# Two expert layers: slots found by one eight-maximum per tile, weights side by side, and GpSimd waits at every fourth transfer

## Chip, core and metric

One core of one Trainium2 chip. The metric is the device time of one execution in microseconds (us): 2992.71 us, the median of 3 runs from 2982.26 to 2994.01.

## What is computed

x has 4 sequences of 1024 tokens of 128 numbers. It passes an encoder with kernel-feature attention, an expert layer, causal attention with 16 heads, and the expert layer once more. The change touches the expert layer alone (each time on a layer-normed x, its result added to x). For each token it is:

```python
logits = x @ router_w.T + expert_bias[None, :]
probs = jax.nn.sigmoid(logits)
top_w, top_idx = jax.lax.top_k(probs, TOP_K)              # 8 of 160 experts
top_w = top_w / (jnp.sum(top_w, axis=-1, keepdims=True) + 1e-09)
top_w = top_w * ROUTED_SCALE
combine = jnp.zeros((T, NUM_EXPERTS), dtype=x.dtype)
combine = combine.at[jnp.arange(T)[:, None], top_idx].set(top_w)
h1 = jax.nn.silu(jnp.einsum('th,eih->eti', x, w_gate))    # 128 -> 64
h1w = h1 * combine.T[:, :, None]
routed = jnp.einsum('eti,ehi->th', h1w, w_down)           # 64 -> 128
shared = jax.nn.silu(x @ w_gate_shared.T) @ w_down_shared.T
return (routed + shared).reshape(B, S, H)
```

## The kernel before

Function `moe` is called twice, as stage "m" and as stage "n"; names in the profile carry that prefix. The 4096 tokens are 32 tiles (TILES) of 128, in two halves (HALVES) of 16 tiles (TPH), and the router takes a half in two windows w of 8 tiles (TPB). Everything is in order on each engine, and engines meet at semaphores.

**Router, per half.** VectorE norms tiles, TensorE turns them and multiplies with the router, ScalarE takes the sigmoid, and VectorE (`choose`) finds the eight highest of each token (`top`, positions in `index`), marks them in `picked` and counts them in `before`. TensorE (`ranks`) multiplies `picked` with the triangular `earlier` to give, for each token and expert, how many earlier tokens took that expert. VectorE (`plan`) decides from the counts where experts with over 128 tokens overflow to. Each expert has one tile of 128 slots of its own (40 static groups of four), and 128 further tiles (32 dynamic groups of four) belong to whoever needs them; which expert a dynamic tile serves is known only at run time (`tile_expert`). `find_places` gives each token its eight slots: line 1199 does so with one instruction for each token column and k (compare `column` with the k-th index, multiply by the rank, sum), 32 in a row for CHUNK = 4 tiles, then some integer steps, and then `placed` goes up.

**Scatter.** GpSimd (line 935) waits for `placed` of a chunk and writes each tile's rows of `xn` to `slots_in` in HBM, one indirect DMA for each k: 128 transfers of 128 rows of 512 bytes per half. It goes through half 0 and then half 1 without a stop. When both are in, it waits for the stores of a half's experts (`stored`) and gathers that half's results (line 945) with 128 transfers of the same size, a tile's eight into a ring of RING = 4 tiles; before tile t it waits until tile t-4 has been summed (`added`).

**Experts, per half.** SyncE waits for all scatters of the half (`scattered`), then loads groups of 512 rows (256 KB, line 900, DEEP = 4 ahead) and stores results (line 905). TensorE turns the rows (line 1023), multiplies with the gate weights (`up`, line 1034) and the down weights (`down`, line 1045); ScalarE copies and applies silu. There are 72 groups, static and dynamic in turn (nine groups of a round hold four dynamic ones). Static groups read weights from `wg` [128, 160, 64] and `wd` [128, 160, 128], which lie in on-chip memory, `wd` twice (once in each half of the partitions). For dynamic groups VectorE copies four experts' weights to `up_w` and `down_w` (lines 1259 and 1260) up to STAGED = 8 dynamic groups ahead.

**Sum.** VectorE (`combine`, lines 1267 to 1271) waits until a tile's eight gathers have landed, multiplies them with `w8` and adds them to x. In half 1 its program is: stage the weights of dynamic group d; after each odd d from STAGED on, sum tile (d - STAGED) // 2. So a tile that has not landed holds up the staging behind it.

Of the kernel before, what the change touches and what calls it, by code (L numbers as in the profile page):

```python
# [8 lines left out]
I32 = mybir.dt.int32  # L9
# [47 lines left out]
STAGED = 8  # L57
RING = 4
CHUNK = 4
# [755 lines left out]
def moe(nc, stage, G, W):  # L815
# [3 lines left out]
    with Memory(nc, stage) as m:  # L819
# [3 lines left out]
        wg = m.sbuf("wg", [P, EXPERTS, INTER])  # L823
        wd = m.sbuf("wd", [P, EXPERTS, DM])
        xn = m.sbuf("xn", [P, TILES, DM])
        x = G.x[:].rearrange("p b t d -> p (b t) d")
        with Region(nc, stage) as r:
# [18 lines left out]
            junk = r.sbuf("junk", [P, TOPK, EXPERTS], BF16)  # L846
            owner = r.sbuf("owner", [P, 1])
            slot = r.sbuf("slot", [P, CHUNK, TOPK])
            slot_i, low = r.sbuf("slot_i", [P, CHUNK, TOPK], I32), r.sbuf("low", [P, CHUNK, TOPK], I32)
# [3 lines left out]
        with Region(nc, stage) as e:  # L853
            rows = e.sbuf("rows", [P, DEEP, GROUP, DM])
            xT = e.sbuf("xT", [P, 2, HALF])
            up_w = e.sbuf("up_w", [P, STAGED, GROUP, INTER])
            down_w = e.sbuf("down_w", [P, STAGED, GROUP // 2, DM])
# [14 lines left out]
        made, xn_ready, turned, xnT_ready, logits_done, logits_taken, probs_ready, picked_ready, counted, plan_ready = (m.sem(n) for n in (  # L872
            "made", "xn_ready", "turned", "xnT_ready", "logits_done", "logits_taken", "probs_ready", "picked_ready", "counted",
# [13 lines left out]
        def _(sp):  # L887
# [4 lines left out]
            sp.dma_start(wg[:], W["w_gateT"]).then_inc(wg_landed, 16)  # L892
            for i in range(2):
                sp.dma_start(wd[i * INTER:(i + 1) * INTER, :, :], W["w_downT"]).then_inc(wd_landed, 16)
# [29 lines left out]
        def _(pool):  # L924
# [5 lines left out]
                                    pattern=[[1, P]], channel_multiplier=-1).then_inc(made, 1)  # L930

            for t in range(TILES):
                pool.wait_ge(placed, t // CHUNK + 1)
                for k in range(TOPK):
                    nc.gpsimd.indirect_dma_start(G.slots_in[t // TPH], bass.IndirectOffsetOnAxis(place[:, t, k:k + 1], 0),  # L935
                                                 xn[:, t, :], None).then_inc(scattered[t // TPH], 16)
            pool.wait_ge(scattered[1], 16 * TPH * TOPK)
            for t in range(TILES):
# [5 lines left out]
                for k in range(TOPK):  # L944
                    nc.gpsimd.indirect_dma_start(got[:, t % RING, k, :], None, G.slots_out[t // TPH],  # L945
# [3 lines left out]
        def _(pe):  # L949
# [23 lines left out]
            def ranks(h, w):  # L973
                to = ps_lo[:].rearrange("p a (b e) -> p (a b) e", b=2)
                if w:
                    pe.wait_ge(rank_taken, 2 * h + 1)
                for t in range(TPB):
                    nc.tensor.matmul(to[:, t, 0:EXPERTS], earlier[:], picked[:, w * TPB + t, :], start=True, stop=False)
                    last = nc.tensor.matmul(to[:, t, 0:EXPERTS], ones_bf[:], before[:, w * TPB + t, :], start=False, stop=True)
# [21 lines left out]
            pe.wait_ge(made, 2)  # L1001
# [857 lines left out]
```

## Time and profile before

| | us |
|---|---|
| median of 3 runs | 2992.71 (2982.26 to 2994.01) |
| the profiled execution | 3000.57 |
| its span, first to last instruction | 2998.8 |
| TensorE busy | 1897.7 (63%) |
| VectorE busy | 1786.1 (60%) |
| GpSimd busy | 1295.3 (43%) |
| ScalarE busy | 1117.8 (37%) |

The second expert layer begins at about 2242 us and ends at 2987 us; the first takes a like part in the middle of the program. GpSimd's spans are those of its indirect DMA instructions (each writes the descriptors of one transfer); what follows each of them is the transfer itself, which shows only where someone waits for it. An idle time is put down to what ended it; "issue" means that nothing the profile shows was waited for.

### The profile page before, as it was taken

The numbers are of one execution on the slowest core, as the hardware profiler recorded it, in microseconds if no ns is written. First come the engines' busy times: TensorE is split into PE (matmuls) and PEld (weight loads), VectorE is DVE, ScalarE is ACT, GpSimd is POOL, SyncE is SP. The second block draws the span as 40 slices with busy tenths as digits, with TensorE's granted clock in tenths as the row PEclk, the third lists the DMA queues.
The fourth block names the chain that finished last, engine by engine and source line by source line (L and its number), as shares of the span: only waits on it lengthen the run. The fifth ranks groups of instructions, "written<-read, shape, count | busy, mean of one in ns | idle before, by whom it ended". The sixth has DMA issues, their size and how long they took to land. (4 is left out here: it accounts for less than half of the span.)

```text
span 2998.8 us, 45609 instructions
## 1 busy us (share of the span) xinstructions
PE 1897.7 (63%) x13711; PEld 1144.5 (38%) x13711; DVE 1786.1 (60%) x5251; ACT 1117.8 (37%) x2082; POOL 1295.3 (43%) x1306
## 2 busy tenths in 40 slices
PE   5888897975322288884006998989982228888400
PEld 3345555563212166553003444444421115656300
DVE  5657566567787832463347776767738773346333
ACT  1234343423111067563002565656651106766400
POOL 0213222223427777776750111111111777777675
PEclk9999898987755589897557898989985558989855
DMA  6800000000081189785216011111008118978522
GB/s 234 340 1 1 0 0 0 0 0 12 30 197 52 50 268 287 251 285 169 52 41 179 18 34 34 34 34 34 17 22 204 51 49 261 287 247 280 185 52 70
DMA packets 151156, 326.95 MB, mean 109 GB/s; under 512 B 30948, under 2 KB 40548, under 8 KB 145556
## 3 DMA queue, kind: packets, MB, share of 16 engines
q1 hardware_dynamic: 118166, 257.12, 27.5%
q0 software_dynamic: 32768, 67.17, 7.6%
q8 instruction: 104, 1.70, 0.2%
q14 instruction: 118, 0.96, 0.1%
HBM read 166.40 MB, written 157.38 MB: 108 GB/s over the span
## 5 line engine op out<-in xcount | busy, mean ns | idle before, releaser
L1712 DVE TENSOR_REDUCE b_peak<-b_psM 128x1 f32<-128x512 f32 (+3 forms) x768 | 377.4, 549 | 121.0 <-PE b_psM L1575 90.7
L1693 ACT ACTIVATE b_pT<-b_psE 128x512 f32<-128x512 f32 (+3 forms) x768 | 324.0, 494 | 250.3 <-PE b_psE L1588 247.9
L935 POOL DMA_INDIRECT slots_in<-n_xn,n_place x256 | 251.3, 982 | 148.9 <-issue 85.7
L935 POOL DMA_INDIRECT slots_in<-m_xn,m_place x256 | 248.9, 972 | 147.3 <-issue 84.9
L945 POOL DMA_INDIRECT n_xn<-slots_out,n_place x256 | 251.5, 982 | 87.3 <-issue 76.5
L945 POOL DMA_INDIRECT m_xn<-slots_out,m_place x256 | 249.2, 974 | 89.3 <-issue 76.8
L1546 POOL TENSOR_SCALAR_AFFINE_SELECT b_pT<-b_pT 128x512 f32<-128x512 f32 x128 | 81.6, 637 | 454.4 <-ACT b_pT L1693 454.4
L1570 PE MATMUL b_psM<-b_kS,b_qS 72*128 72x512 bf16 (+3 forms) x640 | 211.0, 344 | 35.4 <-DMA b_kS<-k_parts 20.9
L1588 PE MATMUL b_psE<-b_qS,b_kS 75*128 75x512 bf16 (+3 forms) x768 | 210.6, 344 | 21.5 <-issue 13.7
L1600 PE MATMUL b_psV<-b_pT,b_vb 128*32 128x512 f32 (+3 forms) x1536 | 172.0, 521 | 8.3 <-POOL b_pT L1546 8.0
L1259 DVE COPY n_up_w<-n_wg 128x64 f32 x256 | 54.8, 215 | 167.8 <-PE n_psY L1045 158.7
L1259 DVE COPY m_up_w<-m_wg 128x64 f32 x256 | 53.9, 211 | 166.7 <-PE m_psY L1045 157.5
L353 POOL TENSOR_TENSOR a_prod<-a_qe,a_ksum 128x1024 f32<-128x1024 f32 x32 | 74.8, 2347 | 144.7 <-ACT a_ksum L530 92.9
L1023 PE MATMUL n_psX<-g_ident,n_rows 128*128 128x128 f32 x576 | 99.6, 298 | 47.2 <-DMA n_rows<-slots_in 45.7
L1023 PE MATMUL m_psX<-g_ident,m_rows 128*128 128x128 f32 x576 | 99.7, 298 | 43.7 <-DMA m_rows<-slots_in 42.5
L190 PE MATMUL b_ps<-g_ident,bn_xn 128*128 128x128 f32 x32 | 6.9, 368 | 185.8 <-DVE bn_xn L178 185.8
L1570 PEld LDWEIGHTS b_psM<-b_kS,b_qS 72*128 72x128 bf16 x640 | 63.5, 101 | 153.8 <-DVE b_peak L1712 116.7
L1267 DVE TENSOR_TENSOR n_xn<-n_xn,n_w 128x1024 f32<-128x1024 f32 x32 | 39.4, 1231 | 134.8 <-DMA n_xn<-slots_out,n_place 134.4
L1575 PE MATMUL b_psM<-b_mask_q,b_ident_bf 128*128 128x128 bf16 x512 | 119.3, 233 | 0.0
L1267 DVE TENSOR_TENSOR m_xn<-m_xn,m_w 128x1024 f32<-128x1024 f32 x32 | 39.3, 1228 | 134.0 <-DMA m_xn<-slots_out,m_place 133.6
L1573 PE MATMUL b_psM<-b_kS,b_qS 72*128 72x128 bf16 x512 | 118.5, 231 | 0.0
L1084 ACT ACTIVATE n_xT<-n_psX 128x512 f32<-128x512 f32 x144 | 86.0, 597 | 87.2 <-PE n_psX L1023 87.2
(346 smaller groups left out, 4609.5 us busy)
## 6 DMA issues: line engine op xcount, KB each, us to landing
slots_in<-a_zeros SPq DMA_DIRECT2D x36, 1024.0 KB, 26.9
m_rows<-slots_in SPq DMA_DIRECT2D x144, 256.0 KB
slots_out<-m_y SPq DMA_DIRECT2D x144, 256.0 KB
n_rows<-slots_in SPq DMA_DIRECT2D x144, 256.0 KB
slots_out<-n_y SPq DMA_DIRECT2D x144, 256.0 KB
m_wd<-in_w_downT SPq DMA_DIRECT2D x2, 5120.0 KB, 54.1
n_wd<-in_w_downT SPq DMA_DIRECT2D x2, 5120.0 KB, 53.3
b_qS<-q_parts SPq DMA_DIRECT2D x48, 192.0 KB
```

The lines of the kernel that those rows point to most:

```text
L935: nc.gpsimd.indirect_dma_start(G.slots_in[t // TPH], bass.IndirectOffsetOnAxis(place[:, t, k:k + 1], 0), xn[:, t, :], None).then_inc(scatt ...
L945: nc.gpsimd.indirect_dma_start(got[:, t % RING, k, :], None, G.slots_out[t // TPH], bass.IndirectOffsetOnAxis(place[:, t, k:k + 1], 0)).th ...
L1023: last = nc.tensor.transpose(psX[:, n % 2, j * P:(j + 1) * P], rows[:, n % DEEP, j, :], G.ident[:])
L1084: nc.scalar.activation(xT[:, n % 2, :], psX[:, n % 2, :], ACT.Copy).then_inc(xT_ready, 1)
L1259: nc.vector.tensor_copy(up_w[:, d % STAGED, j, :], wg[:].rearrange("p e i -> p (e i)")[:, bass.ds(e[j] * INTER, INTER)])
L1570: last = nc.tensor.matmul(psM[:, bank, 0:edge], qS[0:STACK, g, h, qt * P:(qt + 1) * P], kS[0:STACK, g, h, kh * HALF:kh * HALF + edge], sta ...
L1573: nc.tensor.matmul(psM[:, bank, edge:n], qS[0:STACK, g, h, qt * P:(qt + 1) * P], kS[0:STACK, g, h, kh * HALF + edge:kh * HALF + n], start= ...
L1575: last = nc.tensor.matmul(psM[:, bank, edge:n], ident_bf[:], mask_q[:], start=False, stop=True)
L1588: nc.tensor.matmul(psE[:, j % BANKS, q0:HALF], kS[0:STACK + 3, g, h, kt * P:(kt + 1) * P], qS[0:STACK + 3, g, h, half * HALF + q0:(half + ...
L1600: last = nc.tensor.matmul(psV[32 * h:32 * h + 32, half, q0:HALF], vb[:, kt, g * HG + h, :], pT[:, e % KEPT, h, q0:HALF], start=(kt == 0), ...
L1693: nc.scalar.activation(pT[:, e % KEPT, h, q0:HALF], psE[:, j % BANKS, q0:HALF], ACT.Exp, scale=SCALE).then_inc(e_taken, 1)
L1712: nc.vector.reduce_max(to, psM[:, bank, 0:size], AX.X).then_inc(m_taken, 1)
```

## The change

- `find_places` no longer looks up ranks for each of the eight picks. The triangular matrix gets 32768 (PICKED) on its diagonal, so that each of a token's eight experts has a value over 32768, and a third small product adds the expert's number over 256 (`share`). One eight-maximum per tile of these keys then gives all eight, with slot and expert in one number, which integer steps on 64 columns take apart. `placed` goes up once for 8 tiles instead of once for 4.
- The eight come in the order of these keys and not of the scores, so `order_weights` brings the weights `w8` into that order.
- `wg` and `wd` become one tensor `wgd` [128, 160, 192], each expert's gate and down weights side by side, and a dynamic expert's weights are one copy of 192 columns on all partitions. STAGED goes from 8 to 4.
- GpSimd waits before every fourth transfer until all that it has issued before have landed: in the scatter of half 1 and in the gather of half 0, where experts run beside it. The scatter of half 0 and the gather of half 1 have no such waits.

```diff
@@ -54,9 +54,12 @@
...
-STAGED = 8
+STAGED = 4
+BURST = 4
 RING = 4
-CHUNK = 4
+PICKED = 32768.0
+LATER_SLOTS = float(P * (EXPERTS - 1))
+PER_EXPERT = 256.0
@@ -820,8 +823,7 @@
...
-        wg = m.sbuf("wg", [P, EXPERTS, INTER])
-        wd = m.sbuf("wd", [P, EXPERTS, DM])
+        wgd = m.sbuf("wgd", [P, EXPERTS, INTER + DM])
@@ -889,9 +891,9 @@
...
-            sp.dma_start(wg[:], W["w_gateT"]).then_inc(wg_landed, 16)
+            sp.dma_start(wgd[:, :, 0:INTER], W["w_gateT"]).then_inc(wg_landed, 16)
             for i in range(2):
-                sp.dma_start(wd[i * INTER:(i + 1) * INTER, :, :], W["w_downT"]).then_inc(wd_landed, 16)
+                sp.dma_start(wgd[i * INTER:(i + 1) * INTER, :, INTER:], W["w_downT"]).then_inc(wd_landed, 16)
@@ -928,10 +930,15 @@
...
+            pool.wait_ge(made, 2)
+            nc.gpsimd.affine_select(out=earlier[:], in_=earlier[:], compare_op=ALU.not_equal, fill=PICKED, base=0,
+                                    pattern=[[1, P]], channel_multiplier=-1).then_inc(made, 1)
 
             for t in range(TILES):
-                pool.wait_ge(placed, t // CHUNK + 1)
+                pool.wait_ge(placed, t // TPB + 1)
                 for k in range(TOPK):
+                    if t >= TPH and t + k > TPH and k % BURST == 0:
+                        pool.wait_ge(scattered[1], 16 * (TOPK * (t - TPH) + k))
                     nc.gpsimd.indirect_dma_start(G.slots_in[t // TPH], bass.IndirectOffsetOnAxis(place[:, t, k:k + 1], 0),
                                                  xn[:, t, :], None).then_inc(scattered[t // TPH], 16)
             pool.wait_ge(scattered[1], 16 * TPH * TOPK)
@@ -942,6 +949,11 @@
                 if t >= RING:
                     pool.wait_ge(added, t - RING + 1)
                 for k in range(TOPK):
+                    if t < TPH and k:
+                        if k % BURST == 0:
+                            pool.wait_ge(gathered[t % RING], 16 * (TOPK * (t // RING) + k))
+                    elif 0 < t < TPH:
+                        pool.wait_ge(gathered[(t - 1) % RING], 16 * TOPK * ((t - 1) // RING + 1))
                     nc.gpsimd.indirect_dma_start(got[:, t % RING, k, :], None, G.slots_out[t // TPH],
                                                  bass.IndirectOffsetOnAxis(place[:, t, k:k + 1], 0)).then_inc(gathered[t % RING], 16)
@@ -971,12 +983,14 @@
...
                 for t in range(TPB):
                     nc.tensor.matmul(to[:, t, 0:EXPERTS], earlier[:], picked[:, w * TPB + t, :], start=True, stop=False)
-                    last = nc.tensor.matmul(to[:, t, 0:EXPERTS], ones_bf[:], before[:, w * TPB + t, :], start=False, stop=True)
+                    nc.tensor.matmul(to[:, t, 0:EXPERTS], ones_bf[:], before[:, w * TPB + t, :], start=False, stop=False)
+                    last = nc.tensor.matmul(to[:, t, 0:EXPERTS], ones_bf[0:1, :], share[:], start=False, stop=True)
                 last.then_inc(ranked, 1)
@@ -1030,7 +1044,7 @@
...
-                    w = up_w[:, d % STAGED, j, :] if d is not None else wg[:, GROUP * g + j, :]
+                    w = (staged_w[:, d % STAGED, j, :] if d is not None else wgd[:, GROUP * g + j, :])[:, 0:INTER]
@@ -1041,7 +1055,7 @@
...
-                    w = down_w[part, d % STAGED, j // 2, :] if d is not None else wd[part, GROUP * g + j, :]
+                    w = (staged_w[part, d % STAGED, j, :] if d is not None else wgd[part, GROUP * g + j, :])[:, INTER:]
@@ -1177,40 +1191,57 @@
...
-                nc.vector.tensor_tensor(delta[:], delta[:], column[:], ALU.subtract)
+                nc.vector.tensor_scalar(delta[:], delta[:], float(P), None, ALU.mult)
                 nc.vector.tensor_scalar(owner[:], owner[:], float(EXPERTS - 1), None, ALU.min).then_inc(owner_ready, 1)
                 nc.vector.drain()
-                nc.vector.tensor_scalar(delta[:], delta[:], float(P), float(P * (EXPERTS - 1)), ALU.mult, ALU.add)
-                nc.vector.drain()
 
             def find_places(h, w):
+
+
                 dve.wait_ge(ranked, 2 * h + w + 1)
-                over, rank = logits[:, w, :, :], probs[:, w, :, :]
+                over, key = logits[:, w, :, :], probs[:, w, :, :]
                 within = ps_lo[:].rearrange("p a (b e) -> p (a b) e", b=2)[:, :, 0:EXPERTS]
-                nc.vector.scalar_tensor_tensor(over, within, float(P), delta[:].unsqueeze(1).to_broadcast([P, TPB, EXPERTS]),
+                nc.vector.scalar_tensor_tensor(over, within, PICKED + P, delta[:].unsqueeze(1).to_broadcast([P, TPB, EXPERTS]),
                                                ALU.is_ge, ALU.mult)
                 nc.vector.drain()
-                nc.vector.tensor_tensor(rank, within, over, ALU.add).then_inc(rank_taken, 1)
-                nc.vector.drain()
-                for t0 in range(0, TPB, CHUNK):
-                    ix = index[:, w * TPB + t0:w * TPB + t0 + CHUNK, :]
-                    for t in range(CHUNK):
-                        for k in range(TOPK):
-                            nc.vector.scalar_tensor_tensor(junk[:, k, :], column[:], ix[:, t, k:k + 1], rank[:, t0 + t, :],
-                                                           ALU.is_equal, ALU.mult, accum_out=slot[:, t, k:k + 1])
-                        nc.vector.drain()
-                    nc.vector.scalar_tensor_tensor(slot_i[:], ix, float(P), slot[:], ALU.mult, ALU.add)
-                    nc.vector.drain()
-                    t1 = h * TPH + w * TPB + t0
-                    to = place[:, t1:t1 + CHUNK, :]
-                    nc.vector.tensor_scalar(low[:], slot_i[:], P - 1, 2, ALU.bitwise_and, ALU.logical_shift_left)
-                    nc.vector.tensor_scalar(to, slot_i[:], 7, 3, ALU.logical_shift_right, ALU.bitwise_and)
-                    nc.vector.drain()
-                    nc.vector.tensor_scalar(slot_i[:], slot_i[:], ~(GROUP_SLOTS - 1), None, ALU.bitwise_and)
-                    nc.vector.tensor_tensor(to, to, low[:], ALU.bitwise_or)
-                    nc.vector.drain()
-                    nc.vector.tensor_tensor(to, to, slot_i[:], ALU.bitwise_or).then_inc(placed, 1)
-                    nc.vector.drain()
+                nc.vector.tensor_tensor(key, within, over, ALU.add).then_inc(rank_taken, 1)
+                nc.vector.drain()
+                for t in range(TPB):
+                    nc.vector.max(keys[:, t, :], probs[:, w, t, :])
+                nc.vector.drain()
+                t0 = h * TPH + w * TPB
+                to = place[:, t0:t0 + TPB, :]
+                nc.vector.tensor_scalar(key_i[:], keys[:], PER_EXPERT, -PICKED * PER_EXPERT, ALU.mult, ALU.add)
+                nc.vector.drain()
+                nc.vector.tensor_scalar(slot_i[:], key_i[:], 8, None, ALU.logical_shift_right)
+                nc.vector.tensor_scalar(expert_i[:], key_i[:], 255, None, ALU.bitwise_and)
+                nc.vector.drain()
+                nc.vector.tensor_scalar(low[:], slot_i[:], float(P), LATER_SLOTS, ALU.is_ge, ALU.mult)
+                nc.vector.tensor_scalar(to, expert_i[:], float(P), None, ALU.mult)
+                nc.vector.drain()
+                nc.vector.tensor_tensor(to, to, low[:], ALU.max)
+                nc.vector.drain()
+                nc.vector.tensor_tensor(slot_i[:], slot_i[:], to, ALU.add)
+                nc.vector.drain()
+                nc.vector.tensor_scalar(low[:], slot_i[:], P - 1, 2, ALU.bitwise_and, ALU.logical_shift_left)
+                nc.vector.tensor_scalar(to, slot_i[:], 7, 3, ALU.logical_shift_right, ALU.bitwise_and)
+                nc.vector.drain()
+                nc.vector.tensor_scalar(slot_i[:], slot_i[:], ~(GROUP_SLOTS - 1), None, ALU.bitwise_and)
+                nc.vector.tensor_tensor(to, to, low[:], ALU.bitwise_or)
+                nc.vector.drain()
+                nc.vector.tensor_tensor(to, to, slot_i[:], ALU.bitwise_or).then_inc(placed, 1)
+
+            def order_weights(h, w):
+
+                t0 = h * TPH + w * TPB
+                by_score = index[:, w * TPB:(w + 1) * TPB, :].unsqueeze(2).to_broadcast([P, TPB, TOPK, TOPK])
+                weights = w8[:, t0:t0 + TPB, :]
+                nc.vector.tensor_tensor(same[:], expert_i[:].unsqueeze(3).to_broadcast([P, TPB, TOPK, TOPK]), by_score, ALU.is_equal)
+                nc.vector.drain()
+                nc.vector.tensor_tensor(same[:], same[:], weights.unsqueeze(2).to_broadcast([P, TPB, TOPK, TOPK]), ALU.mult)
+                nc.vector.drain()
+                nc.vector.reduce_sum(weights, same[:], AX.X)
+                nc.vector.drain()
 
@@ -1225,9 +1256,10 @@
...
+            nc.vector.tensor_scalar(share[:], column[0:1, :], 1.0 / PER_EXPERT, None, ALU.mult).then_inc(share_ready, 1)
@@ -1240,6 +1272,7 @@
                     find_places(h, w)
                     if w == 0:
                         write_owners(h)
+                    order_weights(h, w)
                 add_shared(h)
@@ -1255,10 +1288,8 @@
...
                 for j in range(GROUP):
-                    part = slice(INTER * (j % 2), INTER * (j % 2 + 1))
-                    nc.vector.tensor_copy(up_w[:, d % STAGED, j, :], wg[:].rearrange("p e i -> p (e i)")[:, bass.ds(e[j] * INTER, INTER)])
-                    last = nc.vector.tensor_copy(down_w[part, d % STAGED, j // 2, :],
-                                                 wd[part, :, :].rearrange("p e d -> p (e d)")[:, bass.ds(e[j] * DM, DM)])
+                    last = nc.vector.tensor_copy(staged_w[:, d % STAGED, j, :],
+                                                 wgd[:].rearrange("p e i -> p (e i)")[:, bass.ds(e[j] * (INTER + DM), INTER + DM)])
                 last.then_inc(staged, 1)
```

GpSimd in the first expert layer, in the gather of half 0, before. The row after `DMA` is destination <- source; names in "waits" are those under which a semaphore was first made, so that those of an earlier stage stand here for the `stored` ones:

```order
L945 DMA m_xn<-slots_out,m_place 128x128 [waits a2_qsT_ready,a2_qT_done,a2_ao_done,a2_qs_ready,a2_kv_out]
L945 DMA m_xn<-slots_out,m_place 128x128 x31
L945 DMA m_xn<-slots_out,m_place 128x128 [waits m_added]
L945 DMA m_xn<-slots_out,m_place 128x128 x7
L945 DMA m_xn<-slots_out,m_place 128x128 [waits m_added]
```

And after:

```order
L957 DMA m_xn<-slots_out,m_place 128x128 [waits a2_ao_done,a2_qsT_ready,a2_ao_taken,a2_qT_done,a2_sums_spread]
L957 DMA m_xn<-slots_out,m_place 128x128 x3
L957 DMA m_xn<-slots_out,m_place 128x128 [waits m_gathered0]
L957 DMA m_xn<-slots_out,m_place 128x128 x3
L957 DMA m_xn<-slots_out,m_place 128x128 [waits m_gathered0]
L957 DMA m_xn<-slots_out,m_place 128x128 x3
L957 DMA m_xn<-slots_out,m_place 128x128 [waits m_gathered1]
```

32 transfers in a row have become groups of four, each behind a wait for the one before it.

VectorE in the second expert layer, from the plan's end to the first slot numbers of a half, before:

```order
L1180 TENSOR_TENSOR n_delta<-n_delta,n_column 128x160
L1181 TENSOR_SCALAR n_owner<-n_owner 128x1
L1183 TENSOR_SCALAR n_delta<-n_delta 128x160
L1190 SCALAR_TENSOR_TENSOR n_logits<-n_ps_lo,n_delta 128x1280
L1193 TENSOR_TENSOR n_probs<-n_ps_lo,n_logits 128x1280
L1199 SCALAR_TENSOR_TENSOR n_junk,n_slot<-n_column,n_index,n_probs 128x160 x32
L1202 SCALAR_TENSOR_TENSOR n_slot_i<-n_index,n_slot 128x32
L1206 TENSOR_SCALAR n_low<-n_slot_i 128x32
L1207 TENSOR_SCALAR n_place<-n_slot_i 128x32
L1209 TENSOR_SCALAR n_slot_i<-n_slot_i 128x32
L1210 TENSOR_TENSOR n_place<-n_place,n_low 128x32
L1212 TENSOR_TENSOR n_place<-n_place,n_slot_i 128x32
```

And after, from the eight-maximum on (the two steps on 1280 columns ahead of it have stayed):

```order
L1210 MAX n_keys<-n_probs 128x8 x8
L1214 TENSOR_SCALAR n_key_i<-n_keys 128x64
L1216 TENSOR_SCALAR n_slot_i<-n_key_i 128x64
L1217 TENSOR_SCALAR n_expert_i<-n_key_i 128x64
L1219 TENSOR_SCALAR n_low<-n_slot_i 128x64
L1220 TENSOR_SCALAR n_place<-n_expert_i 128x64
L1222 TENSOR_TENSOR n_place<-n_place,n_low 128x64
L1224 ISA n_slot_i<-n_slot_i,n_place 128x128
L1226 TENSOR_SCALAR n_low<-n_slot_i 128x64
L1227 TENSOR_SCALAR n_place<-n_slot_i 128x64
L1229 TENSOR_SCALAR n_slot_i<-n_slot_i 128x64
L1230 TENSOR_TENSOR n_place<-n_place,n_low 128x64
```

32 look-ups and six steps for four tiles have become 8 maxima and twelve steps for eight tiles.

## Rows read from the trace of the kernel before

**Rows 1.** Windows by stage, second expert layer: us, each engine's busy (instructions), clock, DMA share, GB/s

```profile
2306.00:2476.00 170.00, 37.61 (x151) 24.91 (x151) 135.19 (x723) 11.04 (x14) 127.79 (x129) 0.54 0.15 51
2476.00:2642.00 166.00, 143.90 (x1440) 102.14 (x1440) 55.07 (x301) 112.76 (x215) 122.38 (x127) 0.94 0.86 274
2646.00:2816.00 170.00, 143.75 (x1420) 101.52 (x1422) 87.43 (x237) 111.75 (x213) 129.14 (x128) 0.94 0.84 269
2821.00:2985.00 164.00, 0.00 (x0) 0.00 (x0) 52.11 (x46) 0.00 (x0) 122.19 (x128) 0.50 0.20 51
```

Engines in order: PE, PEld, DVE (VectorE), ACT (ScalarE), POOL (GpSimd).

**Rows 2.** Waits of GpSimd, second expert layer: us in total, times, longest

```profile
POOL n_xn L945 <- DMA slots_out<-n_y: 7.4, 1, 7.4
```

**Rows 3.** Timeline, end of half 0's scatter: start, us, engine; SP is SyncE

```profile
2473.73 0.97 POOL L935 DMA_INDIRECT slots_in<-n_xn,n_place  x1 [0.30 <-issue]
...
2476.11 4.20 SPq L900 DMA_DIRECT2D n_rows<-slots_in  x5
```

**Rows 4.** Timeline, end of half 1's scatter: first layer, then second layer

```profile
1212.45 0.96 POOL L935 DMA_INDIRECT slots_in<-m_xn,m_place  x1 [0.30 <-issue]
...
1216.55 4.20 SPq L900 DMA_DIRECT2D m_rows<-slots_in  x5
...
1218.56 0.98 POOL L945 DMA_INDIRECT m_xn<-slots_out,m_place  x1 [5.15 <-DMA slots_out<-m_y]
...
2642.48 0.97 POOL L935 DMA_INDIRECT slots_in<-n_xn,n_place  x1 [0.30 <-issue]
2645.87 0.99 POOL L945 DMA_INDIRECT n_xn<-slots_out,n_place  x1 [2.42 <-DMA slots_in<-n_xn,n_place]
```

**Rows 5.** Timeline, gathers and the sums that wait for them; first layer's last wait first

```profile
1391.06 0.94 POOL L945 DMA_INDIRECT m_xn<-slots_out,m_place  x1 [6.72 <-DMA slots_out<-m_y]
...
2780.85 0.95 POOL L945 DMA_INDIRECT n_xn<-slots_out,n_place  x1 [0.30 <-issue]
...
2785.27 1.23 DVE L1267 TENSOR_TENSOR n_xn<-n_xn,n_w 128x1024 f32<-128x1024 f32 x1 [3.30 <-DMA n_xn<-slots_out,n_place]
...
2791.40 0.95 POOL L945 DMA_INDIRECT n_xn<-slots_out,n_place  x1 [0.30 <-issue]
...
2795.11 1.23 DVE L1267 TENSOR_TENSOR n_xn<-n_xn,n_w 128x1024 f32<-128x1024 f32 x1 [6.24 <-DMA n_xn<-slots_out,n_place]
...
2830.11 0.95 POOL L945 DMA_INDIRECT n_xn<-slots_out,n_place  x1 [0.30 <-issue]
...
2832.72 1.23 DVE L1267 TENSOR_TENSOR n_xn<-n_xn,n_w 128x1024 f32<-128x1024 f32 x1 [13.07 <-DMA n_xn<-slots_out,n_place]
```

**Rows 6.** Timeline of VectorE, router of the second layer, and GpSimd's first scatter

```profile
2262.18 1.66 DVE L1139 MAX8 n_top<-n_probs 128x8 f32<-128x160 f32 x7
...
2290.23 0.32 DVE L1180 TENSOR_TENSOR n_delta<-n_delta,n_column 128x160 f32<-128x160 f32 x1
...
2291.39 1.49 DVE L1190 SCALAR_TENSOR_TENSOR n_logits<-n_ps_lo,n_delta 128x1280 f32<-128x1280 f32 x1
...
2294.55 0.39 DVE L1199 SCALAR_TENSOR_TENSOR n_junk<-n_column,n_index,n_probs 128x160 bf16<-128x160 f32 x1
...
2305.01 0.19 DVE L1202 SCALAR_TENSOR_TENSOR n_slot_i<-n_index,n_slot 128x32 int32<-128x32 f32 x1
...
2305.97 0.19 DVE L1212 TENSOR_TENSOR n_place<-n_place,n_slot_i 128x32 int32<-128x32 int32 x1
...
2306.44 1.12 POOL L935 DMA_INDIRECT slots_in<-n_xn,n_place  x1 [63.20 <-DVE n_place L1212]
```

**Rows 7.** Waits of TensorE, both expert stretches of the second layer

```profile
PE n_psX L1023 <- DMA n_rows<-slots_in: 45.7, 50, 6.2
```

**Rows 8.** DMA issues of n_wd with landing, and the page's line on the output

```profile
L894 SPq DMA_DIRECT2D n_wd<-in_w_downT x2: 654/688/723, 2244.9 to 2245.6; - x2
...
DMA to landing us min/median/max: 41.2/53.3/65.5
...
out_x<-g_x SPq DMA_DIRECT2D x1, 2048.0 KB, 8.7
```

More of the change, by code:

```diff
@@ L845, in moe @@
             ends = r.sbuf("ends", [P, 2, EXPERTS])
-            junk = r.sbuf("junk", [P, TOPK, EXPERTS], BF16)
+            share = r.sbuf("share", [1, EXPERTS], BF16)
             owner = r.sbuf("owner", [P, 1])
-            slot = r.sbuf("slot", [P, CHUNK, TOPK])
-            slot_i, low = r.sbuf("slot_i", [P, CHUNK, TOPK], I32), r.sbuf("low", [P, CHUNK, TOPK], I32)
+            keys = r.sbuf("keys", [P, TPB, TOPK])
+            key_i, expert_i, slot_i, low = (r.sbuf(n, [P, TPB, TOPK], I32) for n in ("key_i", "expert_i", "slot_i", "low"))
+            same = r.sbuf("same", [P, TPB, TOPK, TOPK])
             hs = r.sbuf("hs", [INTER, HALF])
@@ L855, in moe @@
             xT = e.sbuf("xT", [P, 2, HALF])
-            up_w = e.sbuf("up_w", [P, STAGED, GROUP, INTER])
-            down_w = e.sbuf("down_w", [P, STAGED, GROUP // 2, DM])
+            staged_w = e.sbuf("staged_w", [P, STAGED, GROUP, INTER + DM])
             hT = e.sbuf("hT", [P, 2, GROUP // 2, P])
@@ L871, in moe @@
             "router_landed", "shared_landed", "wg_landed", "wd_landed"))
-        made, xn_ready, turned, xnT_ready, logits_done, logits_taken, probs_ready, picked_ready, counted, plan_ready = (m.sem(n) for n in (
-            "made", "xn_ready", "turned", "xnT_ready", "logits_done", "logits_taken", "probs_ready", "picked_ready", "counted",
+        made, share_ready, xn_ready, turned, xnT_ready, logits_done, logits_taken, probs_ready, picked_ready, counted, plan_ready = (m.sem(n) for n in (
+            "made", "share_ready", "xn_ready", "turned", "xnT_ready", "logits_done", "logits_taken", "probs_ready", "picked_ready", "counted",
             "plan_ready"))
@@ L973, in ranks @@
             def ranks(h, w):
+                pe.wait_ge(share_ready, 1)
                 to = ps_lo[:].rearrange("p a (b e) -> p (a b) e", b=2)
@@ L999, in shared @@
                     last.then_inc(shared_done, 1)
-            pe.wait_ge(made, 2)
+            pe.wait_ge(made, 3)
             pe.wait_ge(router_landed, 32)
@@ L1227, in _ @@
             norm(0)
-            dve.wait_ge(made, 2)
+            dve.wait_ge(made, 1)
             dve.wait_ge(router_landed, 32)
             nc.vector.tensor_copy(number_f[:], number[:])
+            nc.vector.tensor_scalar(share[:], column[0:1, :], 1.0 / PER_EXPERT, None, ALU.mult).then_inc(share_ready, 1)
             for h in range(HALVES):
```

## The prediction

> **What bounds the kernel now.** I began with the chain that ended last, because it names the engine whose work sets the end: in the second expert layer (stage n) it runs over GpSimd's scatters (line 935) and gathers (line 945). The windows by stage [rows 1] say why. The layer has four stretches of 164 to 170 us: GpSimd scatters half 0; experts of half 0 run while GpSimd scatters half 1; experts of half 1 run while it gathers half 0; it gathers half 1 alone. In all four it has 127 to 129 instructions and is busy 122 to 129 us. TensorE is as busy as it gets (144 us) in the middle two alone. So two works of nearly the same length stand side by side there, and I looked up who waits for whom at their ends. GpSimd's waits there are one of 63.2 us for the first slot numbers [rows 6] and one of 7.4 us for the last stores of experts of half 1 [rows 2]; nearly all else is "issue". In the first layer it also waits for the stores of half 0: its last scatter starts at 1212.45 and its first gather at 1218.56, against 2642.48 and 2645.87 in the second [rows 4], so experts were 2.7 us later than scatters there. GpSimd is therefore the bound nearly everywhere, with 2.7 and 7 us of cover at two places. Its own rhythm is 0.97 us busy and 0.30 us "issue": 1.27 us a scatter [rows 3], 0.95 and 0.30, 1.25 us, a gather [rows 5].
>
> **Waits on every fourth landing.** In half 1's scatter GpSimd now stops before transfers 4, 8, ... 124 of 128 until all issued ones have landed: 31 waits. In half 0's gather it stops at the middle and at the start of each tile but the first: 31 again. Behind the waiting instruction stand all its later transfers, and for those wait SyncE's loads of half 1 (all scatters of that half), VectorE's sum of a tile and, in order behind it on VectorE, the staging of weights. What a wait costs is the time from the start of the last transfer to GpSimd's next start, less the rhythm.
> - With nothing beside it: half 0's last scatter (the 128th) starts at 2473.73 and SyncE, which waits for it, loads at 2476.11, so 2.38 us [rows 3]. A gather starts at 2830.11 and VectorE, which waits for it, at 2832.72, 2.61 us [rows 5]. GpSimd itself takes up a finished wait quickly: slot numbers end at 2305.97 + 0.19 = 2306.16 and it starts at 2306.44 [rows 6], 0.28 us later, where the engines above have their own reaction already in their number; I add 0.2. That is 2.6 - 1.27 = 1.3 us a scatter and 2.8 - 1.25 = 1.55 a gather. The scatter at 2642.48, with a last store in flight, took 3.39 us to the next start [rows 4], or 2.1 of cost: the upper bound of this kind. I take 1.5 for both.
> - Beside experts: scatter 1212.45 to SyncE's load at 1216.55 is 4.10 us [rows 4]; gathers 2780.85 to 2785.27 and 2791.40 to 2795.11 are 4.42 and 3.71 us, mean 4.07 [rows 5]. With 0.2 more, 4.3 - 1.27 = 3.0 us a wait.
>
> *Scatter.* Four transfers beside experts take 3 x 1.27 + 4.3 = 8.1 us. Experts of half 0 took 166 us [rows 1]; thinned, I say 160. That is 20 waits at 3.0 and 11 at 1.5: 60 + 16.5 = **76.5 us**, none of it covered in the second layer, all but 2.7 us in the first.
>
> *Gather.* A tile is eight gathers, 10.1 us before. Experts do two staged groups in 4.5 groups, 166 / 72 x 4.5 = 10.4 us. VectorE sums tile t behind the staging of group 2t+5 (2t+9 before), so staging cannot run far ahead of gathers, and experts are slowed to the gathers' pace of some 15 us a tile. They are then active for about 10.4 in 15 us, so I price 26 waits at 0.65 x 3.0 + 0.35 x 1.5 = 2.5 us and 5, after experts have run out, at 1.5: 65 + 7.5 = **72.5 us**. The 7.4 us of waiting for stores (6.7 in the first layer [rows 5]) become 0.3: experts need tile 12 or 13 at the latest and end before tile 15. So 7.1 and 6.4 us go back.
>
> The Trainium skill's "DMA: Bandwidth & Descriptors", section "Anatomy of one DMA — SWDGE (gpsimd) path", gives 2.0 us plus bytes over 436e3, an estimate of 2.15 us for 64 KB, and says that it is mostly completion latency. The trace agrees where nothing runs beside (2.38 and 2.61 us with the reaction) and disagrees beside experts (4.1). By the page alone all waits would be light ones, which is the first rival.
>
> The same page, section "Queues, rings and completion order", says that each DMA engine takes turns between queues that have work. By it, a software queue empty for part of the time lets loads of rows pass faster. What that could bring is in TensorE's waits for rows: 45.7 us in 50 of them over both halves [rows 7]. It shortens the experts, and those are no longer what ends last.
>
> **Slots by one maximum.** Before: line 1199, 32 instructions per four tiles, from 2294.55 to 2305.01, then four drained steps to 2306.16 [rows 6]: 11.6 us until GpSimd may start. After: eight maxima of 160 (1.66 us for 7, so 1.9) and eight drained steps on 64 elements; four on 32 took 1.15, so 8 x 0.35 = 2.8, with one maximum, one of integer addition in another form whose price no row has, which I bound by the other steps. Together 4.8: 6.8 us less. The plan loses one drained step between 2290.23 and 2291.39 [rows 6], about 0.8. The third product in the ranks (8 small ones) runs while VectorE plans. In all **7.5 us** a layer, at the head of GpSimd's chain. The other 224 instructions per layer of that line lie beside scatters, and so does the new sorting of weights: both are covered by 170 us of scatter of half 0, on whose start alone they bear.
>
> **Weights side by side.** One copy of 192 instead of copies of 64 and 128: VectorE is busy 55 us of 166 in the stage [rows 1], nothing. But the loads now fall into pieces of 256 and 512 B in the on-chip memory. Before, the last had landed 65.5 us after its issue at 2245.6 [rows 8], at 2311; they are needed at 2476. The output's 2 MB goes in 4096 pieces of 512 B in 8.7 us [rows 8]; at that rate 20480 pieces of the down weights and, priced the same each, 20480 of the gate weights take 43.5 us each, 87 in all: 145 us of cover left. The skill's same page, section "Specifications", asks for 512 B or more, below which a write is read first. Doubling the 256 B part by it makes 130 us, still under cover. Fewer staging buffers (4 for 8) still reach nine groups ahead, 20 us, against 1.3 us of copies.
>
> **Sum**, against the profiled execution (span 2998.8, time 3000.57): second layer 76.5 + 72.5 - 7.1 - 7.5 = +134.4; first 76.5 + 72.5 - 6.4 - 2.7 - 7.5 = +132.4. 3000.6 + 267 = 3267. The median shown is 7.9 us below the profiled execution: **3260 us**.
>
> **Rivals.**
> - *Landings stay light*, since bursts leave the queue empty: 31 x 1.3 + 31 x 1.55 = 88 a layer, less 14.6: 2 x 74 - 2.7 = +145, **3137 us**. For it: only 4 transfers are ever in flight. Against it: experts' own loads and stores fill 0.86 of the DMA time [rows 1], 50 of 274 GB/s being scatters.
> - *All waits heavy* (experts keep the queues full to the end, or the waits add time of their own): 62 x 3.0 = 186, less 14.6 and 2.7: +340; with 3.4 a wait, as the 0.6 us between SyncE's and GpSimd's answers would allow, +390: **3330 to 3380 us**.
> - *Staging, not gathers, sets the end of experts of half 1*: each stop of VectorE then delays stores, and GpSimd waits again at tile 16. One tile's worth is 15 us, so +10 to +30 a layer: **3300 us**, in the range.
> - *The other side, faster.* If a landing came before GpSimd reaches its wait, a wait would cost nothing and only the slots' gain would be left: 2 x 7.5, **2978 us**. It decides below 15 / 124 = 0.12 us a wait. Two rows of 2.4 and 2.6 us against a rhythm of 1.27 stand against it; only landings that are counted late in the trace could bring it.
> - *Weights land late*: it begins at 232 us for the loads, 2.7 times my price, and shifts the experts, not the scatters of half 1: under +50 us on top.
>
> **Chances.** Forecast (3200 to 3330) 0.55; light 0.17; heavy 0.2; weights or staging beyond it 0.05; faster or no change 0.03. The range, 3150 to 3375, leaves out part of the light and heavy ends and the last. A measurement here tells about 0.5% (15 us) from no change: faster 0.02, same 0.01, slower 0.97.
>
> **What the profile after would show.** GpSimd's idle time before lines 942 and 957 put down to DMA, 31 times each in the middle stretches, with some 3 us each; the stretch of half 1's scatter near 245 us and of half 0's gather near 240, the first and last unchanged; the first scatter 7.5 us sooner after the start of the layer; no wait for stores; experts of half 1 stretched, of half 0 not. It is wrong if the idle times are near 1.5 (light) or none, or if TensorE waits for weights at the first groups.

## The result and the profile after

The changed kernel takes 3270.84 us (median of 8 runs, 3268.11 to 3276.24) against 2994.44 us of the kernel before in the same comparison: 1.0923 times as long, 95% interval 1.0904 to 1.0943. 3260 us was forecast, within 3150 to 3375. The profiled execution took 3285.86 us, 15 more than the median; its span is 3284.1 us.

The windows by stage of the second expert layer after, as [rows 1] (scatter of half 1 beside experts; the same without them; gather of half 0 with experts; their end; the last gathers of half 0, then those of half 1):

```profile
2608.00:2768.00 160.00, 139.78 (x1405) 99.47 (x1406) 25.15 (x124) 110.82 (x211) 77.64 (x80) 0.94 0.83 264
2768.00:2850.00 82.00, 3.01 (x36) 2.26 (x35) 1.03 (x4) 2.82 (x6) 46.28 (x48) 0.55 0.15 51
2851.00:3062.00 211.00, 152.48 (x1356) 109.34 (x1356) 64.90 (x142) 107.33 (x204) 105.86 (x105) 0.82 0.65 203
3062.00:3090.00 28.00, 9.36 (x84) 6.89 (x84) 7.06 (x13) 6.27 (x12) 14.76 (x16) 0.64 0.33 103
3090.00:3268.00 178.00, 0.00 (x0) 0.00 (x0) 57.80 (x51) 0.00 (x0) 132.88 (x137) 0.50 0.20 51
```

Experts of half 0 are done after 162 us (166 before), and then TensorE stands for 83 us while GpSimd scatters alone. Experts of half 1 are stretched to 221 us. GpSimd's waits and busy spans, from the lines of its scatters and gathers (engine idle before them until, us, times; then first and last start):

```profile
L942 POOL DMA_INDIRECT slots_in<-n_xn,n_place x256: 965/971/1438, 2440.4 to 2849.3; - x128
its engine sat idle before it (us, times) until:
  issue: 147.6, 448
  DMA slots_in<-m_xn,m_place: 87.1, 31
  DMA slots_in<-n_xn,n_place: 86.0, 31
  DVE m_place L1232: 54.9, 1
  DVE n_place L1232: 54.5, 1
...
L957 POOL DMA_INDIRECT n_xn<-slots_out,n_place x256: 948/955/2008, 2851.8 to 3267.0; - x128
...
  DMA m_xn<-slots_out,m_place: 94.7, 31
  DMA n_xn<-slots_out,n_place: 93.3, 31
  DMA slots_in<-n_xn,n_place: 1.5, 1
```

31 waits a stretch, named with the DMA they wait for; what answers [rows 2], the wait for stores, is gone. By places of the second layer: the wait for slot numbers fell from 63.2 [rows 6] to 54.5 us (in the first layer from 62.5 to 54.9); from SyncE's first load of half 0 to the first gather it was 169.8 us and is 242.9, +73; from the first to the last gather it was 335.4 us and is 415.2, +80. The first layer has +72 and +80. These four make 305 us; the span has grown by 285, since the slots gave back 8.7 and 7.5 us and the rest is small differences elsewhere.

### The profile page after: what moved, and what is told of

It reads as the page before. It is cut to its first block and busy times, and to the rows that moved or that the text cites. A ratio compares the mean times of both kernels' runs of the same rounds, so it can differ in the third digit from the quotient of the medians.

```text
span 3284.1 us, 43793 instructions
## 1 busy us (share of the span) xinstructions
PE 1954.5 (60%) x13775; PEld 1173.4 (36%) x13775; DVE 1575.2 (48%) x3801; ACT 1117.7 (34%) x2082; POOL 1296.5 (39%) x1308
## 3 DMA queue, kind: packets, MB, share of 16 engines
q0 software_dynamic: 32768, 67.17, 7.2%
## 5 line engine op out<-in xcount | busy, mean ns | idle before, releaser
L1724 ACT ACTIVATE b_pT<-b_psE 128x512 f32<-128x512 f32 (+3 forms) x768 | 324.1, 494 | 245.3 <-PE b_psE L1619 242.9
L942 POOL DMA_INDIRECT slots_in<-m_xn,m_place x256 | 248.8, 972 | 215.8 <-DMA slots_in<-m_xn,m_place 87.1
L957 POOL DMA_INDIRECT n_xn<-slots_out,n_place x256 | 253.5, 990 | 164.2 <-DMA n_xn<-slots_out,n_place 93.3
L1619 PE MATMUL b_psE<-b_qS,b_kS 75*128 75x512 bf16 (+3 forms) x768 | 208.9, 341 | 21.5 <-issue 11.9
L1037 PE MATMUL n_psX<-g_ident,n_rows 128*128 128x128 f32 x576 | 105.6, 311 | 170.3 <-DMA n_rows<-slots_in 169.8
L1291 DVE COPY m_staged_w<-m_wgd 128x192 f32 x256 | 55.0, 276 | 301.0 <-PE m_psY L1059 295.9
L1291 DVE COPY n_staged_w<-n_wgd 128x192 f32 x256 | 54.1, 274 | 300.0 <-PE n_psY L1059 292.4
L1098 ACT ACTIVATE m_xT<-m_psX 128x512 f32<-128x512 f32 x144 | 86.0, 597 | 214.8 <-PE m_psX L1037 214.8
L1037 PEld LDWEIGHTS m_psX<-g_ident,m_rows 128*128 128x128 f32 x576 | 67.6, 153 | 201.9 <-DMA m_rows<-slots_in 117.5
L1037 PEld LDWEIGHTS n_psX<-g_ident,n_rows 128*128 128x128 f32 x576 | 67.6, 153 | 201.7 <-DMA n_rows<-slots_in 116.1
```

The lines of the kernel that those rows point to most:

```text
L1037: last = nc.tensor.transpose(psX[:, n % 2, j * P:(j + 1) * P], rows[:, n % DEEP, j, :], G.ident[:])
L1098: nc.scalar.activation(xT[:, n % 2, :], psX[:, n % 2, :], ACT.Copy).then_inc(xT_ready, 1)
L1291: last = nc.vector.tensor_copy(staged_w[:, d % STAGED, j, :], wgd[:].rearrange("p e i -> p (e i)")[:, bass.ds(e[j] * (INTER + DM), INTER + ...
L1619: nc.tensor.matmul(psE[:, j % BANKS, q0:HALF], kS[0:STACK + 3, g, h, kt * P:(kt + 1) * P], qS[0:STACK + 3, g, h, half * HALF + q0:(half + ...
L1724: nc.scalar.activation(pT[:, e % KEPT, h, q0:HALF], psE[:, j % BANKS, q0:HALF], ACT.Exp, scale=SCALE).then_inc(e_taken, 1)
```

## The experiments

Ratios are to the kernel before on the same chip. It took 2986 to 2990 us there, but 2994 in the comparison above, from which the expectations start; so medians of different rows are best compared by their ratios, and up to 9 us of a miss can be this difference.

| kernel | median us | before | ratio (95%) |
|---|---|---|---|
| e1 no waits | 2968.19 | 2986.16 | 0.9937 (0.9922 to 0.9952) |
| e2 waits only | 3286.46 | 2986.16 | 1.1007 (1.0989 to 1.1025) |
| e3 slots only | 2967.79 | 2986.16 | 0.9929 (0.9916 to 0.9942) |
| e4 weights only | 2983.41 | 2986.16 | 0.9991 (0.9978 to 1.0004) |
| e5 scatter waits | 3114.90 | 2985.91 | 1.0429 (1.0407 to 1.0452) |
| e6 gather waits | 3116.06 | 2985.91 | 1.0442 (1.0422 to 1.0463) |
| e7 every eighth | 3119.03 | 2985.91 | 1.0447 (1.0424 to 1.0469) |
| e8 eight buffers | 3266.19 | 2985.91 | 1.0936 (1.0913 to 1.0959) |
| e9 moved waits | 3201.45 | 2987.25 | 1.0715 (1.0687 to 1.0743) |
| e10 lagged waits | 2965.01 | 2987.25 | 0.9918 (0.9895 to 0.9940) |
| e11 one wait | 3252.25 | 2989.56 | 1.0879 (1.0848 to 1.0910) |

### The parts one by one (e1 to e4)

The changed kernel less its waits:

```diff
-                    if t >= TPH and t + k > TPH and k % BURST == 0:
-                        pool.wait_ge(scattered[1], 16 * (TOPK * (t - TPH) + k))
...
-                    if t < TPH and k:
-                        if k % BURST == 0:
-                            pool.wait_ge(gathered[t % RING], 16 * (TOPK * (t // RING) + k))
-                    elif 0 < t < TPH:
-                        pool.wait_ge(gathered[(t - 1) % RING], 16 * TOPK * ((t - 1) // RING + 1))
```

> The changed kernel without its 62 waits on landings per expert layer; slots and weights stay as changed. Theory (GpSimd's chain plus exposed landings is the whole slowdown): the median of before, 2994, less what the slots give, 8.3 us + 1.1 us a layer by the two profiles (first scatter 55.8 us after the layer's first GpSimd instruction, before 64.1): 2977 us. Rival (the weights' new layout and four staging buffers carry part of the loss): over 2994, up to 3050, with TensorE waiting for weights in the first groups or for staged ones.

The kernel before plus those lines and BURST = 4:

> The kernel before with the waits alone. Theory: the whole loss is in them, and the slots' gain is missing: 3271 + 17 = 3288 us. Rival (layout and staging share the loss): under 3250. With eight staging buffers here, a third reading (four buffers make the waits worse) would also give less than 3271.

The first kernel with `wgd` and `staged_w` turned back into `wg`, `wd`, `up_w`, `down_w`, and STAGED = 8:

> The kernel before with the new way to the slots alone (no waits, weights and eight staging buffers as before). Theory: 2994 - 17 = 2977 us, the same as without waits, since the layout lies under cover. Rival (earlier scatters meet the same experts and stores, which then end later than GpSimd): 2985 to 2994.

The kernel before with `wgd`, `staged_w` and STAGED = 4 alone:

> The kernel before with the weights side by side and four staging buffers alone. Theory: weights land long before they are needed and VectorE has room: 2994 us, within 5 us. Rival (256-byte pieces land late, or four buffers hold the experts back): 3000 to 3050 us.

Without waits the kernel is 18 us faster than before, the waits alone on the kernel before make it 300 us slower, the slots alone give 18 us, the weights alone nothing that can be told (0.9991, the interval holds 1). So the three parts add up (300 - 18 - 3 = 279, and 276 were measured), and the whole slowdown is the waits'. The rival for e3, that earlier scatters would only wait longer for experts, fell: the wait for slot numbers is 54.5 us there, and those for stores and for the last scatter are 4.2 and 1.5 us, where they were 7.4 and 2.4 (in the first layer the stores are waited for 11.2 us at one place, before 11.9 at two). The rows of e3's GpSimd, waits by cause:

```profile
POOL slots_in L942 <- DVE n_place L1227: 54.5, 1, 54.5
...
POOL n_xn L952 <- DMA slots_out<-n_y: 4.2, 1, 4.2
POOL n_xn L952 <- DMA slots_in<-n_xn,n_place: 1.5, 1, 1.5
```

### The two stretches, the number of waits, the staging (e5 to e8)

e5 keeps only the scatter's two lines of the diff above, e6 only the gather's five:

> The changed kernel with the 31 waits of half 1's scatter alone. Theory: the second layer's stretch grew from 169.8 to 242.9 us, 73 us, the first layer's by 2.7 less: 2977 + 144 = 3121 us. Rival (the two kinds of wait share a cost, as by experts that end later in either case): the two single kernels' losses add up to over 310 us instead of 294.

> The changed kernel with the 31 waits of half 0's gather alone. Theory: the stretch grew from 175.4 to 255.3 us, 80 us a layer, here 5 less in the first: 2977 + 155 = 3132 us. The same rival as for the scatter waits alone.

By the ratios the losses against e1 are 0.0492 and 0.0505, or 147 and 151 us, together 298, where both at once have 0.0986, or 294 us. So they add up within their intervals, and the rival (over 310 us) fell. The gather's was expected dearer than it was (3132 against 3116); half of that is the lower start; the stretch of 255.3 us that it starts from is 253.2 by the transfers' starts, and the rest agrees with the idle time behind gathers, 188 us over both layers in the changed kernel's profile and 177 in e6's.

```diff
-BURST = 4
+BURST = 8
```

> The changed kernel with BURST = 8: 15 waits in each stretch, all at a tile's start. Theory: some 12 heavy waits of 3.1 us and 3 light ones of 1.7 in the scatter, 42 us; in the gather the waits at a tile's start were the cheap ones (1.6 us beyond the rhythm), 15 of them less 7 us of cover, 20 us; 2977 + 2 x 62 = 3100 us. If only the count of waits matters: half of 294, 3124 us. Rival (what costs is that only four transfers are in flight, not the landing of the last): with eight in flight nearly all is gone, under 3020 us.

Half the waits, half the loss: 151 us. The rival fell: by it nearly all of the loss should have gone with eight transfers allowed in flight (under 3020 us). The 3100 that I had expected rested on a misreading: I had taken a tile's start for the cheap waits of the gather. It is the other way round. Timeline of the changed kernel through one tile of that gather (start, us, engine; in brackets the idle time and what ended it):

```profile
2935.30 1.34 POOL L957 DMA_INDIRECT n_xn<-slots_out,n_place  x1 [2.68 <-DMA n_xn<-slots_out,n_place]
...
2938.35 1.66 DVE L1291 COPY n_staged_w<-n_wgd 128x192 f32 x8 [0.22 <-issue]
2939.37 1.12 PE L1048 MATMUL n_psH<-n_xT,n_staged_w 128*64 128x128 f32 x8 [5.22 <-DVE n_staged_w L1291]
...
2942.44 0.95 POOL L957 DMA_INDIRECT n_xn<-slots_out,n_place  x1 [1.95 <-DMA n_xn<-slots_out,n_place]
...
2943.73 1.33 SPq L902 DMA_DIRECT2D n_rows<-slots_in  x1
...
2945.90 0.44 SPq L902 DMA_DIRECT2D n_rows<-slots_in  x1
...
2950.62 1.34 POOL L957 DMA_INDIRECT n_xn<-slots_out,n_place  x1 [3.44 <-DMA n_xn<-slots_out,n_place]
```

When a tile has landed (2935), VectorE sums it, stages the next experts (2938), TensorE goes on (2939) after 5.2 us without weights, and SyncE's loads and stores follow (2943 on). The first four gathers of the next tile have passed by then, and the wait in the tile's middle leaves 1.95 us idle; the last four share the DMA engines with 512 KB a group, and the wait at the next tile's start leaves 3.44. By the idle times of all of them the mean is 2.3 us in a tile's middle and 3.8 at its start. BURST = 8 keeps just the latter. Not all of the difference is traffic: from tile 4 on GpSimd waits at a tile's start for `added` too, which has long gone up. In e7 the starts of tiles 1 and 2 have no such wait and those of tiles 14 and 15 do, and all four are light ones:

```profile
2742.45 0.95 POOL L957 DMA_INDIRECT n_xn<-slots_out,n_place  x1 [1.80 <-DMA n_xn<-slots_out,n_place]
2754.97 0.95 POOL L957 DMA_INDIRECT n_xn<-slots_out,n_place  x1 [1.83 <-DMA n_xn<-slots_out,n_place]
...
2915.73 1.34 POOL L957 DMA_INDIRECT n_xn<-slots_out,n_place  x1 [2.35 <-DMA n_xn<-slots_out,n_place]
...
2929.30 1.34 POOL L957 DMA_INDIRECT n_xn<-slots_out,n_place  x1 [2.28 <-DMA n_xn<-slots_out,n_place]
```

```diff
-STAGED = 4
+STAGED = 8
```

> The changed kernel with eight staging buffers again, waits kept. Theory: GpSimd's chain sets the end and experts of half 1 end 30 us before its gathers do, so a longer lead of the staging changes nothing: 3271 us within 10. Rival (VectorE's stops with only four buffers hold the experts, and those the gathers): 3210 to 3250 us.

3266 us, 1.0936 against 1.0923: nothing, as expected. TensorE's waits for staged weights fall from 46.4 to 29.9 us, which shows that they were not what set the end:

```profile
PE n_psX L1037 <- DMA n_rows<-slots_in: 170.8, 29, 85.8
PE n_psH L1048 <- DVE n_staged_w L1291: 29.9, 6, 8.1
```

### What of a wait is the experts' doing, and what its own (e9 to e11)

The same number of waits where no experts run:

```diff
-                    if t >= TPH and t + k > TPH and k % BURST == 0:
-                        pool.wait_ge(scattered[1], 16 * (TOPK * (t - TPH) + k))
+                    if (t or k) and t < TPH and k % BURST == 0:
+                        pool.wait_ge(scattered[0], 16 * (TOPK * t + k))
...
-                    if t < TPH and k:
+                    if t >= TPH and k:
...
-                    elif 0 < t < TPH:
+                    elif t > TPH:
```

> The changed kernel with its 62 waits moved to where no experts run: half 0's scatter and half 1's gather. Theory (a wait costs what the last transfer's landing takes beyond GpSimd's rhythm, and that is short when nothing runs beside): the idle times behind light waits in the changed kernel were 1.54 and 2.02 us, less the rhythm's 0.30, mean 1.5 us; 31 of them in the scatter 46 us, 31 at 1.5 in the gather 46; 2968 + 2 x 92 = 3152 us. Rival (a wait costs the same 2.5 to 2.7 us anywhere, by itself and not by what runs beside): 31 x 2.5 + 31 x 2.7 a layer, 2968 + 322 = 3290 us.

3201 us lies between theory and rival. Its idle times behind DMA in the second layer are 66.5 us in the scatter and 62.7 in the gather (86.0 and 93.3 in the changed kernel), so a wait does cost less alone, but more than the 1.5 us that I had put in. Three things make up the 25 us a layer that were missing. The gather's waits, priced like the scatter's at 1.54 and 2.02 us idle, leave 1.8 in a tile's middle and 2.25 at its start, 7.4 us over all 31:

```profile
3004.01 1.34 POOL L957 DMA_INDIRECT n_xn<-slots_out,n_place  x1 [2.27 <-DMA n_xn<-slots_out,n_place]
...
3010.87 0.95 POOL L957 DMA_INDIRECT n_xn<-slots_out,n_place  x1 [1.76 <-DMA n_xn<-slots_out,n_place]
```

The stores of half 1 are waited for 11.3 us instead of e1's 4.8 (in the first layer 7.3 instead of 6.5). And the weight loads are still under way when half 0's scatter starts, so that its first two waits are some 11 us too long. The DMA engines are full until about 2412 us (share 0.99 from 2406 to 2412, 0.22 in the 5 us after):

```profile
2395.96 0.97 POOL L942 DMA_INDIRECT slots_in<-n_xn,n_place  x1 [0.30 <-issue]
2405.39 0.97 POOL L942 DMA_INDIRECT slots_in<-n_xn,n_place  x1 [8.46 <-DMA slots_in<-n_xn,n_place]
...
2416.04 0.96 POOL L942 DMA_INDIRECT slots_in<-n_xn,n_place  x1 [5.87 <-DMA slots_in<-n_xn,n_place]
```

That, too, is a landing that takes longer beside other transfers: 8.46 us idle beside the weight loads, 1.54 beside nothing.

Waits that lag by a burst, with most of the instructions kept (in the scatter):

```diff
+        bursts = [scattered[1], m.sem("odd_bursts")]
...
-                    if t >= TPH and t + k > TPH and k % BURST == 0:
-                        pool.wait_ge(scattered[1], 16 * (TOPK * (t - TPH) + k))
+                    b = (TOPK * (t - TPH) + k) // BURST
+                    if b >= 2 and k % BURST == 0:
+                        pool.wait_ge(bursts[b % 2], 16 * BURST * (b // 2))
...
+                    if 0 < t < TPH and k == BURST:
+                        pool.wait_ge(gathered[(t - 1) % RING], 16 * TOPK * ((t - 1) // RING + 1))
```

> The changed kernel with waits that lag by one burst: in half 1's scatter two semaphores take turns and GpSimd waits before a burst of four for the landing of the burst before the last; in half 0's gather it waits in the middle of a tile for the tile before. At most eight transfers are in flight, and most of the same wait instructions are there (30 and 15). Theory (only the exposed landing costs): four transfers take 5.1 us and a landing 2.4 to 4.5, so the waits are nearly always over when reached: 2968 us, at most 10 more. Rival (the wait instructions themselves, or the bound on transfers in flight, cost): 2990 to 3100 us.

2965 us, as fast as without waits. GpSimd's waits for its scatters in both layers:

```profile
POOL slots_in L948 <- DMA slots_in<-n_xn,n_place: 2.4, 8, 0.3
POOL slots_in L948 <- DMA slots_in<-m_xn,m_place: 1.8, 6, 0.3
```

None is longer than the rhythm's own 0.3 us. Behind gathers there is none at all. The bound on transfers in flight is eight in the scatter; in the gather it is twelve and not eight, since the wait comes when half of the next tile has been issued. Neither these wait instructions nor these bounds cost anything, and they bring nothing either (0.9918, e1 0.9937). What the changed kernel pays is the landing of a burst's last transfer, which GpSimd watches without issuing.

The wait for slot numbers only where it can be open:

```diff
-                pool.wait_ge(placed, t // TPB + 1)
+                if t % TPB == 0:
+                    pool.wait_ge(placed, t // TPB + 1)
```

> The changed kernel with the wait for slot numbers only at every eighth tile, where it can be open; at the other tiles' starts GpSimd then waits for one semaphore, the landing, instead of two. In the changed kernel every light wait at a tile's start left 2.02 us idle and every one in a tile's middle 1.54. Theory (a wait that is long over costs nothing in a running queue, but 0.48 us when GpSimd has stopped anyway): the 2.02 become 1.54, 14 tile starts a layer, 6.7 us, 3271 - 13 = 3258 us. Rival (a tile's first transfer is dearer by itself): 2.02 stay, 3271 us.

3252 us. At a place without experts the changed kernel's waits alternate, in a tile's middle and at its start:

```profile
2776.99 0.96 POOL L942 DMA_INDIRECT slots_in<-n_xn,n_place  x1 [1.54 <-DMA slots_in<-n_xn,n_place]
...
2783.81 0.96 POOL L942 DMA_INDIRECT slots_in<-n_xn,n_place  x1 [2.02 <-DMA slots_in<-n_xn,n_place]
```

In e11 all of these are 1.53 or 1.54, at tiles' starts as well, and the scatter's idle time behind DMA fell from 86.0 and 87.1 to these sums:

```profile
POOL slots_in L943 <- DMA slots_in<-m_xn,m_place: 77.6, 31, 4.7
POOL slots_in L943 <- DMA slots_in<-n_xn,n_place: 74.8, 31, 4.1
```

So the second wait costs 0.48 us although it is long over. The gain is 13 us by the ratios (1.0879 against 1.0923), what was worked out, and 19 by the medians; the intervals of 6 to 9 us on the ratios leave room for either. The 20.7 us by which these two lines are shorter hold a part that is not this wait's: the profiled execution of the changed kernel was 15 us over its median, and e5, with the same scatter waits, idles 83.6 and 83.8 us behind them.

## Why the prediction was right, by its own steps

- **GpSimd is the bound nearly everywhere**: right. The waits added 324 us of idle time over both layers; less 38 us given back (stores 7.1 and 6.4, first gather 0.9 and 3.6, slots 8.7 and 7.5, and a pause put down to "issue" in half 1's scatter, 5.5 us before and 3.1 after, 4.7 and 3.1 in the first layer), that makes the 285 us by which the span grew.
- **The price of a scatter's wait.** Foreseen were 20 waits beside experts at 3.0 and 11 alone at 1.5, 76.5 us. The trace has 19 until experts end, idle 62.8 us, which is 3.0 each less the rhythm's 0.30, and 12 after, 23.3 us idle, 1.64 each: 76.7 us. That it came out so exactly is in part luck: one single landing beside experts [rows 4] stood for waits that cost 1.7 to 4.8 us, and half of them carry the 0.48 us of the second wait, which the prediction did not have (without it, in e11, the 19 idle 54.9 us, 2.6 each less the rhythm). Experts of half 0 took 162 us for the 160 foreseen.
- **The price of a gather's wait.** 72.5 us were foreseen, 93.3 - 31 x 0.30 = 84.0 measured (85.4 in the first layer), 24 us too little in both. The step that was off is the mixture, 65% at 3.0 and 35% at 1.5: it took gathers and experts as independent, but the landing of a tile itself starts the experts, and their traffic meets the wait at the next tile's start, while in a tile's middle, from tile 5 on, most waits are as light as e9's without experts (2.0 us of cost in a middle on the mean, 3.5 at a start). And it had no second wait: 12 tile starts at some 0.45 us are about 5 of the 11.5 us missing in the second layer, an estimate from e7 and e9, as no run takes that wait out of the gather. The slowing of experts to the gathers' pace was right (221 us). The stretch of half 0's gather is 253 us (2851.8 to 3105.0) for the 240 foreseen, that of half 1's scatter 243 for 245.
- **Cover given back.** The wait for stores is gone as foreseen, 7.1 us. The first gather follows the last scatter after 2.5 us instead of 3.39, another 0.9, which was not; in the first layer after 2.5 instead of 6.1, 3.6 us where 2.7 were foreseen.
- **Slots.** 7.5 us a layer were foreseen; the wait for slot numbers is shorter by 8.7 and 7.5, and e3 has 18 us for both layers. From the first maximum to GpSimd's start it takes 4.9 us (2435.45 to 2440.38), with 4.8 foreseen to the last step.
- **Weights.** Cover held: e4 is equal. In windows of ten us the DMA engines are full until about 2465, 79 us after the first weights' issue at 2386.5 (87 foreseen), 144 us before SyncE's first load at 2608.9. The 130 us of the doubled price for the 256 B pieces do not show.
- **Staging buffers**: right (e8).
- **Against the time**: the sum gave 3267 for a profiled execution that took 3286. The gather's 24 us are the larger part of what was missing, and small terms on the other side (first gather, pause, slots) took some back. The median, 3271, lies 15 us under its profiled execution and not 7.9, so that 3260 came nearer to the median than the sum did to its own execution is luck.
- **Rivals.** Landings that stay light (3137) fell with 3.0 us beside experts; e9 shows that even alone, with second waits and weight loads in the way, waits cost 233 us. All heavy (3330 to 3380) fell with the light ones at 1.54; its second reading, waits that add time of their own, holds in small, 0.48 us at a tile's start. Staging as what sets the end fell with e8, late weights with e4. Faster fell. The Trainium skill's fixed cost of about 2.0 us a transfer, mostly completion latency ("DMA: Bandwidth & Descriptors", section "Anatomy of one DMA — SWDGE (gpsimd) path"), agrees with what stands alone (1.54 us idle after 0.97 of issue, 2.5 from start to the next start) and not with what stands beside experts (3.3 us idle on the mean, 4.3 from start to start), as it was weighed.

## What to carry to other kernels

An engine that issues transfers one after the other hides their landing behind the next issue; a wait on its own last transfer exposes what is left of the landing, here 1.2 to 5.2 us beside other work of 1.27 us a transfer. Where transfers in flight must be bounded, let the wait lag by a burst, with two semaphores in turn: here that cost nothing. Before adding a wait to an engine, see whether it is the one that sets the end, and price the wait by a landing read beside the same traffic. The part of this change worth keeping is the slots' eight-maximum: 2968 us, 0.7% under the kernel before.

## What had not been expected of the hardware

- A wait for a semaphore that is long over is free while GpSimd's instructions follow one another (0.30 us between transfers with or without it), but costs 0.48 us when it stands beside one that GpSimd had to stop for (2.02 against 1.54 us, and 1.54 in e11 without it). In the gather it goes with some 0.45 us more idle time and a span of 1.34 instead of 0.95 us for the transfer behind it (the four rows of e7).
- A GpSimd transfer of 64 KB landed some 1.2 us beyond the rhythm alone (1.5 for a gather), about 3 us beside experts and 8 us at the one wait that lay wholly beside the weight loads (8.46 us idle). The landing grows with what else the DMA engines have to move; which part of them holds it up is not shown.
